# Splitting the experts' weights inside the expert bodies, with the experts ordered by their early counts

## The chip, the cores and the metric

One core of one Trainium2 chip. The metric is the device time of one execution in microseconds (us). Five engines are meant below: PE (TensorE, matrix products), ACT (ScalarE), DVE (VectorE), POOL (GpSimd) and SP (SyncE, which here only issues DMAs and waits).

## The reference

4096 tokens (4 x 1024) of width 256 go through a cross attention (8 heads of 64, 77 context rows), and then through a layer of 8 experts, of which each token takes 2:

```python
x = x + attention(layernorm(x), ctx)           # softmax over 77 keys, 8 heads, then @ Wo + bo
h = layernorm(x)
top_w, top_i = top_k(h @ gate, 2)              # of 8 experts
p = softmax(top_w)
x = x + sum_k p[k] * (silu(h @ w0[e_k]) * (h @ w1[e_k])) @ wo[e_k]
```

w0 and w1 are 256 x 512 per expert, wo is 512 x 256, all in 32-bit floats: 512 KB each.

## The kernel before

Tokens are worked in 32 tiles of 128. Every engine runs the same list of bodies, and a body i does a different stage for different tiles: normalised input of tile i+4 (ACT, L685), its transpose on PE (L1259), high and low 16-bit halves (ACT L662, DVE L862), scores of tile i+1 (PE, L1126 to L1128), their row maximum (DVE L961), eight exponentials (ACT L672), scaling by the sum (POOL L549), transpose of the probabilities (PE L1235, ACT L679), output of tile i-2 (PE L1215). Every second body also chooses the experts of two finished tiles (`pair`): normalisation with a power on POOL (L527), the two largest logits, a rank within each expert by products with masks (PE L1226 to L1229), and four scatters by POOL (L519) that put the two tiles' rows, once for each chosen expert, into the expert's region of a buffer `expert_rows`. Bodies -4 to 11 are straight code, 12 to 27 a rolled loop of four bodies per turn (`A_LOOP`), 28 to 37 straight again.

PE computes with 16-bit halves: a product of 32-bit numbers is three matmuls, high x high, high x low, low x high (`split_product`). The experts' weights must therefore be split too. Per expert they are 3072 columns of 32-bit numbers. They come by three DMAs of 512 KB into a buffer `stage` of one expert's size (L400, L417). Body i splits quarter i: ACT makes `w_hi` (768 columns, L691), DVE in the next body `w_lo` (L854), and SP then loads the next expert over the finished part. So 32 bodies split 32 quarters, all within the attention.

The experts work through 71 tiles of 128 rows (`NF`), each belonging to one expert. Body i of this stage has on PE the down product of tile i-2 (L1126 to L1128, 256 columns) and the up products of tile i+1 (512 columns), on ACT the silu (L711), the high half of the hidden tile (L716) and the weighted output `yo` (L753), on DVE `product` (L987) and `low_half` (L991), on SP the transposing loads (L423 for input rows, L469 for the hidden tile, from the buffer `stage`), on POOL the scatter-add into the output (L576). Bodies 0 to 11 are straight, 12 to 67 rolled (`F_LOOP`), the rest straight.

Which expert and which rows a tile has stands in tables that DVE computes on one partition. The first `NE` = 16 tiles are "early": whole tiles that are already complete after the first 12 pairs (`EARLY`), from `early_steps` in attention bodies 28 to 31. The table of the other 55 comes from `late_steps` in expert bodies 3 to 10; the rolled loop starts behind it. The engines read the tables into registers, four entries per four bodies (`entries`). In expert bodies 5 to 8 SP and ACT also fill the ends of the experts' regions (`fill_pad`), each with a register load.

The first three tiles' up products, products and halves are woven into the attention's bodies 32 to 36 (`TAIL` = 32). PE waits there for 31 split quarters, and for the 32nd before the expert bodies.

Of the kernel before, what the change touches and what calls it, by code (L numbers as in the profile page):

```python
# [5 lines left out]
P = 128  # L6


def xattn_moe(nc, x_in, ctx_in, wq_in, wk_in, wv_in, wo_in, bo_in, gate_in, w0_in, w1_in, w2_in, out):
    f32, f16 = mybir.dt.float32, mybir.dt.float16  # L10
    i32, u32 = mybir.dt.int32, mybir.dt.uint32
# [27 lines left out]
    EARLY, NE = 12, 16  # L39
# [21 lines left out]
    with stack:  # L61
# [82 lines left out]
        def weights(tile, ex, first, n):  # L144

            flat = tile[:, :, :].rearrange("p a n -> p (a n)")
            return flat[:, bass.ds(ex * WE + first, n)]


        taken = {"hi": 0, "lo": 0}  # L150

        def early(where, shape, half=False):

            area = {"hi": w_hi, "lo": w_lo}[where][:, :, :].rearrange("p a n -> p (a n)")
# [43 lines left out]
        yo = x[:, 0:4, :]  # L198

# [6 lines left out]
        eid_f = xn[0:1, 0, 2 * NF:2 * NF + NL]  # L206

        past_1 = xn[0:1, 1, 0:NE * E].rearrange("p (j e) -> p j e", e=E)
        upto_1 = xn[0:1, 0, 2 * NF:2 * NF + E * E].rearrange("p (n m) -> p n m", n=E)
        eid_1, rowj_1, differs_1 = (xn[0:1, 1, NE * E + n * NE:NE * E + (n + 1) * NE] for n in range(3))  # L210
# [3 lines left out]
        differs = prob[0:1, 1, 3 * NL + E * E:4 * NL + E * E]  # L214
# [19 lines left out]
        early_chain early_table early_rows""".split()  # L234
# [33 lines left out]
        TAIL = NT  # L268
        A_FIRST, A_LAST = -4, 2 * (NW - 1) + 7
        A_LOOP = (12, NT - 4)  # L270

        F_FIRST, F_LAST = 0, NF + 1
        F_LOOP = (12, (NF - 3) // 4 * 4)
        assert NE == F_LOOP[0] + 4

        PAD_AT = 5

        def attend(eng, body):
# [6 lines left out]
            def straight(i):  # L285
                def pair(o):
                    w = (i - o) // 2
                    return (w, w % 2) if (i - o) % 2 == 0 and 0 <= w < NW else None

                def part(c):  # L290
                    return divmod(i + c, 4) if 0 <= i + c < 4 * E else None
                body(i, i % 4, lambda c: 0 <= i + c < NT, pair, part)
# [3 lines left out]
            with eng.Fori(A_LOOP[0] // 4, A_LOOP[1] // 4) as ii:  # L296
                for q in range(4):
# [3 lines left out]

                    def part(c, q=q):
                        return ii + (q + c) // 4, (q + c) % 4
                    body(ii * 4 + q, q, lambda c: True, pair, part)
# [74 lines left out]
        def _(sp):  # L379
# [27 lines left out]
            def body(i, q, live, pair, part):  # L407
# [17 lines left out]
            def first_loads():  # L425

                for n in range(2):
                    sp.wait_ge(scattered[n], 16 * 2 * TOPK * EARLY // 2)
# [918 lines left out]
```

## Time and profile before

| | us |
|---|---|
| median of 3 runs | 525.87 |
| lowest and highest | 521.67, 530.8 |
| the profiled execution | 522.97 |
| its span | 521.0 |

The profile shows one execution. Attention's bodies run from about 45 to 222 us, the experts from there to the end. An engine's busy time is the union of its instructions' time; an instruction's duration can overlap its successor's, so the distance between starts is the better price. Text such as `[0.25 <-DVE xT_lo L862]` behind a row is the idle time of the engine before it and the work that ended it; "issue" stands where the profile names no work.

### The profile page before, as it was taken

To read this page: it belongs to the slowest core of one execution; us is meant where nothing else is said; L and a number is where in the kernel's file an instruction comes from. 1 tells how busy PE (TensorE), PEld (TensorE's weight loads), DVE (VectorE), ACT (ScalarE), POOL (GpSimd) and SP (SyncE) were. 2 spreads that over 40 slices of the span, in tenths; PEclk is the share of its full clock that TensorE was granted. 3 is DMA by queue.
4 is the path that set the end of the run, shared out by engine and by line. 5 is a ranking of instruction groups with operands and counts; after the bars stand their busy time and mean duration, and the time that the engine had idled before them with its cause. 6 is when DMAs were issued, how large, how long until landed. Compare 5 with 4: busy or idle time off the path is not lost.

```text
span 521.0 us, 12737 instructions
## 1 busy us (share of the span) xinstructions
PE 481.3 (92%) x2940; PEld 315.6 (61%) x2941; DVE 295.3 (57%) x988; ACT 303.8 (58%) x949; POOL 263.3 (51%) x280
## 2 busy tenths in 40 slices
PE   8879899999999998689899999999999999999991
PEld 4547777777777776455455565565565556555551
DVE  1865799999999999875443333333333333333330
ACT  3555999999998997654334343434434444443440
POOL 9000227888888887766433433343343334344343
PEclk9968999999999999999999999999999999999995
DMA  8940034445543554368997978888888988888873
GB/s 246 313 132 1 0 126 152 135 155 157 185 143 114 172 184 129 91 153 158 211 150 117 141 122 139 133 138 128 126 133 141 138 133 134 126 133 142 129 105 50
DMA packets 159950, 71.86 MB, mean 138 GB/s; under 512 B 128892, under 2 KB 153137, under 8 KB 159921
## 3 DMA queue, kind: packets, MB, share of 16 engines
q1 hardware_dynamic: 135697, 52.66, 44.9%
q0 software_dynamic: 13424, 18.23, 20.4%
q10 hardware_dynamic: 10800, 0.63, 1.6%
q8 instruction: 12, 0.20, 0.1%
q14 instruction: 17, 0.14, 0.1%
HBM read 18.93 MB, written 24.64 MB: 84 GB/s over the span
## 4 chain that ended last, share of the span: by engine, by line
PE 44%; POOL 15%; issue 12%; DMA 8%; SPq 7%; DVE 7%; ACT 6%; POOLq 1%; ACTq 0%; DVEq 0%
PE ps L1126 13%; PE ps L1127 13%; PE ps L1128 13%; POOL expert_rows L519 8%; DMA a_hi<-stage 3%; POOL prob L549 3%; DMA out<-x,note 3%; SPq L469 2%; ACT prob L672 2%; SPq L423 2%; POOL r L527 2%; SPq L329 2%; DVE a_lo L787 1%; PE ps L1174 1%; PE ps L1173 1%
## 5 line engine op out<-in xcount | busy, mean ns | idle before, releaser
L1126 PE MATMUL ps<-w_hi,a_hi 128*128 x568 | 185.5, 327 | 11.0 <-DMA a_hi<-stage 8.2
L576 POOL DMA_INDIRECT out<-x,note x71 | 110.4, 1555 | 163.4 <-DMA out<-x,note 81.6
L1128 PE MATMUL ps<-w_hi,a_hi 128*128 x568 | 185.5, 327 | 0.0
L1127 PE MATMUL ps<-w_lo,a_hi 128*128 x568 | 185.4, 326 | 0.0
L987 DVE SCALAR_TENSOR_TENSOR stage<-ps,stage 128x512 f32<-128x512 f32 x71 | 49.1, 692 | 123.8 <-PE ps L1128 113.0
L716 ACT ACTIVATE stage<-stage 128x512 f16<-128x512 f32 x71 | 44.7, 630 | 97.4 <-DVE stage L987 95.5
L1126 PEld LDWEIGHTS ps<-w_hi,a_hi 128*128 128x128 f16 x568 | 55.6, 98 | 53.8 <-issue 19.0
L1215 PE MATMUL ps<-b_all,pT 128*128 128x264 f32 (+1 forms) x320 | 78.5, 392 | 8.2 <-DVE logit L938 6.5
L672 ACT ACTIVATE prob<-ps,bias 128x77 f32<-128x77 f32 x256 | 79.3, 346 | 10.5 <-DVE bias L965 10.4
L519 POOL DMA_INDIRECT expert_rows<-rows,row_at x64 | 70.9, 1108 | 17.5 <-issue 15.0
L991 DVE TENSOR_TENSOR stage<-stage 128x512 f16<-128x512 f32 x71 | 49.1, 692 | 50.9 <-ACT stage L716 50.9
L1128 PEld LDWEIGHTS ps<-w_hi,a_hi 128*128 128x128 f16 x568 | 55.7, 98 | 36.5
L711 ACT ACTIVATE stage<-ps 128x512 f32<-128x512 f32 x71 | 42.4, 597 | 59.2 <-PE ps L1128 52.9
L1127 PEld LDWEIGHTS ps<-w_lo,a_hi 128*128 128x128 f16 x568 | 55.6, 98 | 34.8
L1215 PEld LDWEIGHTS ps<-b_all,pT 128*128 128x128 f32 x320 | 58.3, 190 | 21.7 <-issue 8.8
L549 POOL TENSOR_TENSOR prob<-prob,rtot 128x616 f32<-128x616 f32 x32 | 39.0, 1219 | 60.3 <-DVE rtot L931 58.7
L672 ACT ACTIVATION_READ_ACCUMULATOR prob<-ps,bias 128x1 f32 x256 | 58.2, 228 | 0.0
L753 ACT ACTIVATE x<-ps,note 128x256 f32<-128x256 f32 x71 | 33.7, 474 | 10.8 <-PE ps L1128 9.6
L1126 PE MATMUL ps<-a_hi,xT_hi 128*128 (+2 forms) x128 | 37.8, 296 | 0.0
L1128 PE MATMUL ps<-a_hi,xT_lo 128*128 (+2 forms) x128 | 37.8, 295 | 0.0
L1127 PE MATMUL ps<-a_lo,xT_hi 128*128 (+2 forms) x128 | 37.8, 295 | 0.0
L854 DVE SCALAR_TENSOR_TENSOR w_lo<-stage,w_hi 128x768 f16<-128x768 f32 (+1 forms) x32 | 30.2, 945 | 1.0 <-PE ps L1128 0.6
(205 smaller groups left out, 605.1 us busy)
## 6 DMA issues: line engine op xcount, KB each, us to landing
stage<-in_L_ffn_w_kernel SPq DMA_DIRECT2D x16, 512.0 KB, 4.3
x<-in_x SPq DMA_DIRECT2D x4, 1024.0 KB, 11.3
stage<-in_L_ffn_wo_kernel SPq DMA_DIRECT2D x8, 512.0 KB
out<-x SPq DMA_DIRECT2D x32, 128.0 KB
expert_rows<-pad SPq DMA_DIRECT2D x11, 136.0 KB, 5.8
a_hi<-expert_rows SPq DMA_TRANSPOSE x71, 3.6
a_hi<-stage SPq DMA_TRANSPOSE x71, 3.4
note<-expert_rows ACTq DMA_DIRECT2D x71, 1.0 KB
```

The source lines that it names most:

```text
L519: nc.gpsimd.indirect_dma_start(xg[:, :], bass.IndirectOffsetOnAxis(ap=row_at[:, wp, tile, k:k + 1], axis=0), rows[:, wp, tile, :], None).t ...
L549: nc.gpsimd.tensor_tensor(prob[:, sl, 0:HL].rearrange("p (h l) -> p h l", h=H), prob[:, sl, 0:HL].rearrange("p (h l) -> p h l", h=H), rtot ...
L576: nc.gpsimd.indirect_dma_start(out[:, :], bass.IndirectOffsetOnAxis(ap=note_u[:, sl, 1:2], axis=0), yo[:, sl, :], None, compute_op=ALU.add ...
L672: last = nc.scalar.activation(prob[:, sl, h * L:(h + 1) * L], ps[:, BS + 2 * sl + b, at:at + L], ACT.Exp, bias=bias[:, sl, h:h + 1], scale ...
L711: nc.scalar.activation(silu, ps[:, FA + sl, :], ACT.Silu, scale=1.0 / SW).then_inc(s["silu_ready"], 1)
L716: nc.scalar.activation(halves[:, sl, 0:F], hid[:, sl, :], ACT.Copy).then_inc(s["hhi_ready"], 1)
L987: v.scalar_tensor_tensor(hid[:, sl, :], ps[:, FB + sl, :], SH / SW, silu, ALU.mult, ALU.mult).then_inc(s["hid_ready"], 1)
L991: v.tensor_tensor(halves[:, sl, F:2 * F], hid[:, sl, :], halves[:, sl, 0:F], ALU.subtract).then_inc(s["hlo_ready"], 1)
L1126: mm(dst, hi, w_hi_, start=first, stop=False)
L1127: mm(dst, hi, w_lo_, start=False, stop=False)
L1128: return mm(dst, lo, w_hi_, start=False, stop=final)
L1215: last = mm(ps[:, BY, 0:DX], pT[:, sl, c * P:(c + 1) * P], b_all[:, bass.ds(b, 1), c, :].rearrange("p a n -> p (a n)"), start=(c == 0), st ...
```

## The change

`EARLY` becomes 10 and `NE` 32. The buffers `w_hi`, `w_lo` and `stage` go. In their place is one buffer of nine regions, each large enough for one expert's unsplit 32-bit weights or for its two halves. SP loads all eight experts unsplit into regions 0 to 7 in attention bodies 4 to 11 (24 DMAs of 512 KB). In bodies 24 and 25 DVE sorts the experts by how many whole tiles each has after ten pairs. The expert in place n is then split from its own region into the one that place n-1 has left (place 0 into region 8). With at least 32 early tiles and the fullest expert first, tile t needs at most place t//4, and PE waits for just so many quarters.

The quarters of places 0 and 1 are split in attention bodies 26 to 29 and 31 to 34 on ACT, one body later on DVE; the other 24 in expert bodies 2 to 25, one each. At the first quarter of a place ACT and DVE each load two registers (source and target region). `silu`, `hid`, `halves` and the small tables now lie in the part of `x` that tiles 4 to 18 leave, so that DVE's sort waits until their stores are done. The tables give PE a region instead of an expert. `A_LOOP` becomes (12, 20) and `F_LOOP` (28, 68): 8 attention bodies and 16 expert bodies more are straight code. DVE's wait for all setup jobs in body 1 goes; SP has it in body 4.

```diff
-    EARLY, NE = 12, 16
+    EARLY, NE = 10, 32
+    FIRST = NE // E
...
-        w_hi = sb("w_hi", [P, E * 4, WPART], f16)
-        w_lo = sb("w_lo", [P, E * 4, WPART], f16)
         WE = 4 * WPART
+        wt = sb("wt", [P, (E + 1) * 2 * WE], f16)
+        w_raw = wt[:, :].bitcast(f32)
+        tab_src = sb("tab_src", [1, E], i32)
+        tab_dst = sb("tab_dst", [1, E], i32)
+        def weights(half, region_n, first, n):
+            return wt[:, bass.ds(region_n * (2 * WE) + (half * WE + first), n)]
+        def unsplit(region_n, first, n):
+            return w_raw[:, bass.ds(region_n * WE + first, n)]
...
-        stage = sb("stage", [P, WE])
-        silu = stage[:, 0:F]
-        hid = stage[:, F:3 * F].rearrange("p (s f) -> p s f", s=2)
-        halves = stage[:, 3 * F:5 * F].bitcast(f16).rearrange("p (s n) -> p s n", s=2)
         yo = x[:, 0:4, :]
+        FREED = 19
+        xf = x[:, :, :].rearrange("p t d -> p (t d)")
+        silu = xf[:, 4 * D:4 * D + F]
+        hid = xf[:, 6 * D:6 * D + 2 * F].rearrange("p (s f) -> p s f", s=2)
+        halves = xf[:, 10 * D:10 * D + 2 * F].bitcast(f16).rearrange("p (s n) -> p s n", s=2)
...
+        SORT = 2 * EARLY + 4
         A_FIRST, A_LAST = -4, 2 * (NW - 1) + 7
-        A_LOOP = (12, NT - 4)
+        A_LOOP = (12, 20)
-        F_LOOP = (12, (NF - 3) // 4 * 4)
+        F_LOOP = (28, (NF - 3) // 4 * 4)
+        SPLIT_A, SPLIT_F = SORT + 2, 2
+        def split_in(a, f):
+            n = a - SPLIT_A if a is not None else f - SPLIT_F + 8
+            if a is not None and n >= 4:
+                n = n - 1 if n > 4 else 32
+            return divmod(n, 4) if (0 <= n < 8 if a is not None else 8 <= n < 4 * E) else None
...
-            w_dst = [stage[:, m * KD * F:(m + 1) * KD * F].rearrange("p (k f) -> p k f", k=k) for m, k in enumerate((KD, KD, KF))]
-            for m in range(3):
-                sp.dma_start(w_dst[m], w_src[m][0]).then_inc(w_loaded[m], 16)
+            def load_weights(ex):
+                for m, k in enumerate((KD, KD, KF)):
+                    sp.dma_start(unsplit(ex, m * KD * F, KD * F).rearrange("p (k f) -> p k f", k=k), w_src[m][ex]).then_inc(w_loaded[m], 16)
...
+                    if isinstance(i, int) and t == FREED:
+                        sp.wait_ge(s["x1_stored"], 16 * FREED)
+                        sp.sem_inc(s["x_freed"], 1)
-                if part(-1) and part(-1)[1] > 0 and (part(3) or not isinstance(i, int)):
-                    ex, quarter = part(-1)
-                    m = quarter - 1
-                    sp.wait_ge(s["w_lo_ready"], ex * 4 + (m + 2))
-                    sp.dma_start(w_dst[m], w_src[m][bass.ds(ex + 1, 1)].rearrange("e p k f -> (e p) k f")).then_inc(w_loaded[m], 16)
...
+                if isinstance(i, int) and i == 4:
+                    sp.wait_ge(s["setup_done_pe"], len(jobs))
+                    sp.wait_ge(s["setup_copied"], sum(by_act))
+                    sp.wait_ge(s["setup_lo"], sum(by_dve))
+                    sp.wait_ge(s["ln1_ready"], 2)
+                if isinstance(i, int) and 4 <= i < 4 + E:
+                    load_weights(i - 4)
...
-                if part(0):
-                    ex = part(0)[0]
-                    for m in {0: (0,), 1: (0, 1), 2: (1, 2), 3: (2,)}[q]:
-                        act.wait_ge(w_loaded[m], ex * 16 + 16)
-                    nc.scalar.activation(one(w_hi, ex * 4 + q), stage[:, q * WPART:(q + 1) * WPART], ACT.Copy, scale=SW).then_inc(s["w_hi_ready"], 1)
+                if isinstance(i, int) and split_in(i, None):
+                    high_weights(*split_in(i, None))
...
+            def high_weights(n, quarter):
+                if n == 0 and quarter == 0:
+                    act.wait_ge(s["sorted"], 1)
+                    for m in range(3):
+                        act.wait_ge(w_loaded[m], 16 * E)
+                if quarter == 0:
+                    need(act, s["w_lo_ready"], 4 * n)
+                    regions[n] = [act.value_load(tab[0:1, n:n + 1], min_val=0, max_val=E) for tab in (tab_src, tab_dst)]
+                src, dst = regions[n]
+                nc.scalar.activation(weights(0, dst, quarter * WPART, WPART), unsplit(src, quarter * WPART, WPART),
+                                     ACT.Copy, scale=SW).then_inc(s["w_hi_ready"], 1)
...
+                if isinstance(i, int) and split_in(None, i):
+                    high_weights(*split_in(None, i))
...
+            def low_weights(n, quarter):
+                dve.wait_ge(s["w_hi_ready"], 4 * n + quarter + 1)
+                if quarter == 0:
+                    regions[n] = [dve.value_load(tab[0:1, n:n + 1], min_val=0, max_val=E) for tab in (tab_src, tab_dst)]
+                src, dst = regions[n]
+                v.scalar_tensor_tensor(weights(1, dst, quarter * WPART, WPART), unsplit(src, quarter * WPART, WPART), SW,
+                                       weights(0, dst, quarter * WPART, WPART), ALU.mult, ALU.subtract).then_inc(s["w_lo_ready"], 1)
-                if isinstance(i, int) and i == 1:
-                    dve.wait_ge(s["setup_done_pe"], len(jobs))
-                if q % 2 == 1 and part(-1):
-                    lower_weights(*part(-1))
+                if q % 2 == 1 and isinstance(i, int) and split_in(i - 1, None):
+                    low_weights(*split_in(i - 1, None))
+                if isinstance(i, int) and SORT <= i < SORT + 2:
+                    sort_steps(i - SORT)
...
+            def sort_steps(n):
+                if n == 0:
+                    dve.wait_ge(s["base_ready"], EARLY)
+                    dve.wait_ge(s["x_freed"], 1)
+                    link2(v.tensor_tensor(full_i[:, :], base[0:1, EARLY % 2, :], region[0:1, :], ALU.subtract))
+                    link2(v.tensor_scalar(full[:, :], full_i[:, :], P.bit_length() - 1, None, ALU.logical_shift_right))
+                    link2(v.scalar_tensor_tensor(fullest[:, :], full[:, :], float(E), iota_e[0:1, :], ALU.mult, ALU.subtract))
+                    link2(v.tensor_tensor(more[:, :, :], all_places(fullest), fullest.unsqueeze(2).to_broadcast([1, E, E]), ALU.is_gt))
+                    link2(v.tensor_reduce(place[:, :], more[:, :, :], AX.X, ALU.add))
+                else:
+                    link2(v.tensor_tensor(is_at[:, :, :], all_places(place), iota_e[0:1, :].unsqueeze(2).to_broadcast([1, E, E]), ALU.is_equal))
+                    v.tensor_tensor(by_place[:, :, :], is_at[:, :, :], all_places(iota_e[0:1, :]), ALU.mult)
+                    v.tensor_tensor(by_place_2[:, :, :], is_at[:, :, :], all_places(full[:, :]), ALU.mult)
+                    v.memset(hr[:, 0:1], 0.0)
+                    link2(v.tensor_tensor(by_place_3[:, :, :], is_at[:, :, :], all_places(region[0:1, :]), ALU.mult))
+                    v.tensor_reduce(es[:, :], by_place[:, :, :], AX.X, ALU.add)
+                    v.tensor_reduce(fs[:, :], by_place_2[:, :, :], AX.X, ALU.add)
+                    link2(v.tensor_reduce(rs[:, :], by_place_3[:, :, :], AX.X, ALU.add))
+                    v.tensor_copy(tab_src[:, :], es[:, :])
+                    link2(v.tensor_scalar(hr[:, 1:E], es[:, 0:E - 1], -float(E), None, ALU.add))
+                    v.tensor_scalar(tab_dst[:, :], hr[:, :], float(E), None, ALU.add).then_inc(s["sorted"], 1)
...
+                elif n == 2:
+                    v.scalar_tensor_tensor(offn[:, :], es[:, :], 2.0, offn[:, :], ALU.mult, ALU.add)
                     v.tensor_tensor(differs_1[:, 1:NE], eid_1[:, 1:NE], eid_1[:, 0:NE - 1], ALU.not_equal)
-                    link2(v.tensor_tensor(past_1[:, :, :], past_1[:, :, :], off[:, :].unsqueeze(1).to_broadcast([1, NE, E]), ALU.mult))
+                    link2(v.tensor_tensor(of_place_1[:, :, :], past_1[:, :, :], off[:, :].unsqueeze(1).to_broadcast([1, NE, E]), ALU.mult))
+                    link2(v.tensor_reduce(rowj_1[:, :], of_place_1[:, :, :], AX.X, ALU.add))
+                    link2(v.tensor_tensor(of_place_1[:, :, :], past_1[:, :, :], offn[:, :].unsqueeze(1).to_broadcast([1, NE, E]), ALU.mult))
+                    link2(v.tensor_reduce(note_1[:, :], of_place_1[:, :, :], AX.X, ALU.add))
                 else:
-                    v.tensor_copy(tab_e[:, 0:NE], eid_1[:, :])
-                    link2(v.tensor_reduce(rowj_1[:, :], past_1[:, :, :], AX.X, ALU.add))
+                    dve.wait_ge(s["xT_ready"], NT)
                     v.tensor_scalar(tab_new[:, 0:NE], differs_1[:, :], 16.0, None, ALU.mult)
-                    link2(v.scalar_tensor_tensor(rowj_1[:, :], iota_j[:, 0:NE], float(P), rowj_1[:, :], ALU.mult, ALU.add))
-                    v.tensor_copy(tab_row[:, 0:NE], rowj_1[:, :])
-                    link2(v.tensor_scalar(rowj_1[:, :], rowj_1[:, :], float(ROW), float(D), ALU.mult, ALU.add))
-                    v.scalar_tensor_tensor(tab_note[:, 0:NE], eid_1[:, :], 2.0, rowj_1[:, :], ALU.mult, ALU.add).then_inc(s["early_table"], 1)
...
             def up(t, q, ex):
                 sl = q % 2
+                if isinstance(t, int):
+                    pe.wait_ge(s["w_lo_ready"], 4 * (min(t // FIRST, E - 1) + 1))
...
-                    pe.wait_ge(s["w_lo_ready"], 4 * E - 1)
+                    pe.wait_ge(s["region_table"], 1)
+                    pe.wait_ge(s["w_lo_ready"], 4 * E)
```

## Rows read from the trace of the kernel before

**Rows 1.** Busy time by stretch: PE, PEld, DVE, ACT, POOL; PEclk, DMA share, GB/s
```profile
60.00:113.00 53.00, 51.54 (x328) 40.75 (x327) 49.97 (x229) 52.06 (x230) 33.91 (x43) 1.00 0.42 137
...
113.00:193.00 80.00, 75.17 (x476) 58.78 (x474) 75.22 (x328) 75.05 (x319) 69.03 (x83) 1.00 0.45 146
...
262.00:500.00 238.00, 235.00 (x1438) 139.71 (x1437) 84.31 (x126) 100.69 (x180) 92.79 (x61) 1.00 0.85 133
```

**Rows 2.** Timeline, DVE (start, duration in us): row maxima of tiles 3, 12, 28, 31
```profile
63.82 0.78 DVE L961 TENSOR_REDUCE top<-ps 128x8 f32<-128x616 f32 x1
...
108.61 0.80 DVE L961 TENSOR_REDUCE top<-ps 128x8 f32<-128x616 f32 x1
...
192.59 0.80 DVE L961 TENSOR_REDUCE top<-ps 128x8 f32<-128x616 f32 x1
...
209.92 0.78 DVE L961 TENSOR_REDUCE top<-ps 128x8 f32<-128x616 f32 x1
```

**Rows 3.** Groups of instructions, 60 to 220 us: the split's two halves
```profile
L691 ACT ACTIVATE w_hi<-stage 128x768 f32 (+1 forms) x31 | 27.4, 885 | 0.0
...
L854 DVE SCALAR_TENSOR_TENSOR w_lo<-stage,w_hi 128x768 f32 (+1 forms) x31 | 29.3, 945 | 0.3
```

**Rows 4.** Timeline, POOL: scatters (L519), scalings (L549); DVE: a low half of a quarter
```profile
96.59 0.94 DVE L854 SCALAR_TENSOR_TENSOR w_lo<-stage,w_hi 128x768 f16<-128x768 f32 x1
...
96.88 1.48 POOL L519 DMA_INDIRECT expert_rows<-rows,row_at  x1 [0.30 <-issue]
...
98.39 1.22 POOL L549 TENSOR_TENSOR prob<-prob,rtot 128x616 f32<-128x616 f32 x1
...
108.50 1.22 POOL L549 TENSOR_TENSOR prob<-prob,rtot 128x616 f32<-128x616 f32 x1
...
222.18 0.96 POOL L519 DMA_INDIRECT expert_rows<-rows,row_at  x1 [0.30 <-issue]
```

**Rows 5.** Waits, 60 to 220 us: total, times, longest
```profile
POOL expert_rows L519 <- issue: 12.3, 52, 0.3
```

**Rows 6.** Timeline, PE: starts of two bodies
```profile
88.56 2.39 PE L1215 MATMUL ps<-b_all,pT 128*128 128x264 f32 x10
...
93.29 2.46 PE L1215 MATMUL ps<-b_all,pT 128*128 128x264 f32 x10
```

**Rows 7.** Timeline, ACT: a high half and what follows it, attention's start
```profile
51.27 0.89 ACT L691 ACTIVATE w_hi<-stage 128x768 f16<-128x768 f32 x1
...
52.00 1.43 ACT L635 ACTIVATE b_all<-ps 128x264 f32<-128x264 f32 x4
```

**Rows 8.** Timeline, DVE: small operations of the early table
```profile
197.16 0.21 DVE L1009 TENSOR_TENSOR xn<-not_after,full 1x64 f32<-1x64 f32 x1
...
202.59 0.27 DVE L1014 TENSOR_TENSOR xn<-iota_j,ends 1x128 f32<-1x128 f32 x1
```

**Rows 9.** Timeline, SP: issue of three loads of 1 MB
```profile
7.96 6.58 SPq L394 DMA_DIRECT2D x<-in_x  x3
```

**Rows 10.** Timeline, ACT, SP and PE, steady expert loop; last, DMA issues
```profile
301.28 1.24 SPq L469 DMA_TRANSPOSE a_hi<-stage  x1
...
304.46 0.47 ACT L753 ACTIVATE x<-ps,note 128x256 f32<-128x256 f32 x1
...
305.96 0.60 ACT L711 ACTIVATE stage<-ps 128x512 f32<-128x512 f32 x1 [1.03 <-PE ps L1128]
...
306.78 0.27 PE L1126 MATMUL ps<-w_hi,a_hi 128*128 x1
...
a_hi<-stage SPq DMA_TRANSPOSE x71, 3.4
```

**Rows 11.** Timeline, ACT: the silu behind four register loads, expert body 8
```profile
257.04 0.60 ACT L711 ACTIVATE stage<-ps 128x512 f32<-128x512 f32 x1 [2.54 <-issue]
```

**Rows 12.** Timeline, DVE: starts of product(2) and product(14)
```profile
233.59 0.69 DVE L987 SCALAR_TENSOR_TENSOR stage<-ps,stage 128x512 f32<-128x512 f32 x1 [1.32 <-ACT stage L711]
...
283.35 0.69 DVE L987 SCALAR_TENSOR_TENSOR stage<-ps,stage 128x512 f32<-128x512 f32 x1 [1.82 <-PE ps L1128]
```

More of the change, by code:

```diff
@@ L138, in xattn_moe @@
         done = sb("done", [1, E])
-        w_hi = sb("w_hi", [P, E * 4, WPART], f16)
-        w_lo = sb("w_lo", [P, E * 4, WPART], f16)
         WE = 4 * WPART
-        def weights(tile, ex, first, n):
-            flat = tile[:, :, :].rearrange("p a n -> p (a n)")
-            return flat[:, bass.ds(ex * WE + first, n)]
+        wt = sb("wt", [P, (E + 1) * 2 * WE], f16)
[6 more added lines that the diff above has]
+            return w_raw[:, bass.ds(region_n * WE + first, n)]
         taken = {"hi": 0, "lo": 0}
         def early(where, shape, half=False):
-            area = {"hi": w_hi, "lo": w_lo}[where][:, :, :].rearrange("p a n -> p (a n)")
+            area = wt[:, {"hi": 0, "lo": E * WE}[where]:{"hi": E * WE, "lo": 2 * E * WE}[where]]
             size = 1
@@ L405, in _, with body @@
             sp.dma_start(out[T:T + P, :], pad[:, 0:D]).then_inc(s["spare_filled"], 16)
-            def body(i, q, live, pair, part):
+            def body(i, q, live, pair):
                 if live(-3):
@@ L521, in scatter, with body @@
                     rows[:, wp, tile, :], None).then_inc(scattered[wp], 16)
-            def body(i, q, live, pair, part):
+            def body(i, q, live, pair):
                 if pair(4):
@@ L655, in _, with body @@
             taking = {-2: batch(0), -1: batch(1), 0: batch(2)}
-            def body(i, q, live, pair, part):
+            def body(i, q, live, pair):
                 if live(2):
@@ L850, in _, with body @@
             stats(range(TX, TX + 4))
-            def lower_weights(ex, quarter):
-                dve.wait_ge(s["w_hi_ready"], ex * 4 + (quarter + 1))
-                v.scalar_tensor_tensor(one(w_lo, ex * 4 + quarter), stage[:, quarter * WPART:(quarter + 1) * WPART], SW,
-                                       one(w_hi, ex * 4 + quarter), ALU.mult, ALU.subtract).then_inc(s["w_lo_ready"], 1)
-            def body(i, q, live, pair, part):
+            regions = {}
+            def low_weights(n, quarter):
[5 more added lines that the diff above has]
+                                       weights(0, dst, quarter * WPART, WPART), ALU.mult, ALU.subtract).then_inc(s["w_lo_ready"], 1)
+            def body(i, q, live, pair):
                 if live(2):
@@ L1206, in _, with body @@
             making = {-4: HEADS[:3], -3: [*HEADS[3:], *batch(0)], -1: batch(1), 0: [*batch(2), *batch(3)]}
-            def body(i, q, live, pair, part):
+            def body(i, q, live, pair):
                 if live(-2):
@@ L1260, in body @@
                     last.then_inc(s["xT_ready"], 1)
-            half = (w_hi, w_lo)
             def of_expert(i, n):
-                return entries(mybir.EngineType.PE, tab_e, i, n, -2, 1, E - 1)
+                return entries(mybir.EngineType.PE, tab_e, i, n, -2, 1, E)
             def up(t, q, ex):
                 sl = q % 2
+                if isinstance(t, int):
+                    pe.wait_ge(s["w_lo_ready"], 4 * (min(t // FIRST, E - 1) + 1))
                 pe.wait_ge(xin_loaded[q], (t - q) * 4 + 16)
@@ L1275, in up @@
                             ps[:, bank + sl, :], gT[:, q, k, :], gT[:, q, KD + k, :],
-                            *(weights(tile, ex, (m * KD + k) * F, F) for tile in half), k == 0, k == KD - 1)
+                            *(weights(half, ex, (m * KD + k) * F, F) for half in range(2)), k == 0, k == KD - 1)
                     last.then_inc(s[ready], 1)
@@ L1287, in fbody @@
                             ps[:, FO + sl, 0:D], hT[:, sl, c, :], hT[:, sl, KF + c, :],
-                            *(weights(tile, ex, 2 * KD * F + c * D, D) for tile in half), c == 0, c == KF - 1)
+                            *(weights(half, ex, 2 * KD * F + c * D, D) for half in range(2)), c == 0, c == KF - 1)
                     last.then_inc(s["down_ready"], 1)
```

133 lines of the change are left out of this document (74 added, 59 removed).

## Prediction

> **What bounds the kernel now.** I read the busy time by stretches first [rows 1]. In the attention's straight bodies (60 to 113 us) and in its rolled loop (113 to 193) PE, DVE and ACT are all busy 94 to 98% of the time, and POOL 64% and 86%; from 262 us on only PE is full. So the experts are bound by PE, and attention is a stage where four engines stand level: taking work from two of them gives only as much as the other two allow.
>
> The second view is the pace, from the starts of the row maxima, one per token tile [rows 2]. Tiles 3 to 12 take (108.61-63.82)/9 = 4.98 us each (straight code); tiles 12 to 28 (192.59-108.61)/16 = 5.25 (rolled code, the same work); the last three (209.92-192.59)/3 = 5.78. A rolled body costs 0.27 us more than a straight one.
>
> The third view is what the weights' split takes there: 0.89 us on ACT and 0.95 us on DVE per tile [rows 3].
>
> The fourth asks what is left when the split is gone. POOL: two softmax scalings of the same phase stand 108.50-98.39 = 10.11 us apart, so POOL does a pair's work at 5.06 us per tile [rows 4]; in front of its scatters it waits at most 0.3 us, 52 times, for nothing but its own issue [rows 5]. One term can shrink: the third scatter of a pair took 1.48 us while a w_lo ran beside its start, and 0.96 us in the tail with none [rows 4]; 0.52 us back per pair makes POOL's floor 9.6 us per pair, 4.8 per tile. PE: its body from 88.56 to 93.29 lasted 4.73 us [rows 6], and every second body adds four short rank products: floor 4.75. With the split gone I take 4.81 straight, POOL's, and 0.25 less for rolled bodies (5.0).
> POOL's stretched scatter is what the Trainium skill describes (SBUF — State Buffer, "SBUF: two separate sides"): a VectorE instruction with two SBUF inputs holds the port pair it shares with GpSimd for the whole instruction, and GpSimd blocks. The trace agrees: w_lo ended at 97.53 and the scatter 0.83 us later. By the rule taken alone, every overlap of the 32 w_lo would come back, 30 us of POOL at most; by the rows it is 0.5 us a pair, and the sum goes by the rows.
>
> **The parts.**
> (a) Start. The first w_hi stand in ACT's stream between xn and the copies that PE waits for; one takes 0.73 us to the next start [rows 7]. Three of them and the dropped wait of DVE for all setup jobs: -2.0 (bounds 0 and -2.7).
> (b) Tiles 3 to 11, straight in both: 9 x (4.98-4.81) = -1.5. (-2.1 at PE's floor, 0 if POOL's scatter doesn't shrink.)
> (c) Bodies 12 to 19, rolled in both: 8 x 0.25 = -2.0 (0 to -3).
> (d) Bodies 20 to 27, now straight: 8 x (5.25-4.81) = -3.5. Against it the sort in bodies 24 and 25 on DVE: 16 small operations, nine of them linked (each waits for the one before), by those of today (0.21 us [rows 8]; the unlinked ones overlap, about 0.12) 9 x 0.22 + 7 x 0.12 = 2.8 us, of which the DVE's freed time hides about half: +1.5. And the first quarters, split in bodies 26 and 27, with two register loads on ACT and two on DVE: +1.4. Sum -0.6.
> (e) Bodies 28 to 31, where DVE is alone at the limit (5.78 us per tile). The tables have 32 entries instead of 16, so their products and sums run over 256 elements. Today 64 elements take 0.21 and 128 take 0.27 [rows 8]; the line through them gives 0.40 for 256. Seven such, two operations more in all: +1.8 us; one w_lo less (-0.95). +1.0.
> (f) The change from attention to experts: four splits on ACT and DVE in bodies 31 to 35, where today one is left. Both engines have waits there, the last two splits stand before product(2): +0.8 (0 to +2).
> (g) Weight loads. 24 of 512 KB are issued in bodies 4 to 11, three per body, ahead of the stores of x. Three loads of 1 MB cost SP 6.58 us when the rings were full [rows 9], so 8 bodies' loads take about 24 x 1.1 to 24 x 2.2 = 26 to 53 us of SP against 40 us for the bodies. SP falls at most some 15 us behind; behind it wait the stores of x1, and only body 22 (about 50 us later) asks for them. POOL's scatters share the DMA engines, but a row buffer is written again two pairs, some 10 us, later. I cost it at 0; uncovered it is rival 3.
> (h) Expert bodies 2 to 25 get one split each. The steady body: ACT's yo follows the high half at 304.46, and the next silu starts at 305.96 after 1.03 us of waiting for PE [rows 10]. A w_hi (0.73) fits into that gap. After the low half follow 3.4 us of transposing DMA [rows 10]; down(18) starts on PE at 306.78 and its transpose was issued at 301.28, so 2.1 us are spare. DVE: product, wait for ACT and low half are about 0.7 each, 2.1 us of 3.90; w_lo's 0.95 fits too. What doesn't fit: in every fourth body (6, 10, 14, 18, 22) ACT and DVE each load two registers. A load of four cost ACT at most 1.3 us: it sat idle 2.54 instead of about 1.0 [rows 11]. Two, 0 to 1.3 each, say 0.9: that body gets 2.1+0.7+0.9+0.9+0.95, about 5 us, 1.1 late, which the spare 2.1 covers and three following bodies win back. In bodies 3 to 10 DVE also makes the late tables (312 elements per long operation, 0.45 us by the line of (e), today's bodies hold one or two), and in 5 to 8 ACT fills pads: there body 6 and body 8 add up to about 3.5 us of lateness, 1.4 more than is spare. The early experts today already take (283.35-233.59)/12 = 4.15 us per tile from product(2) to product(14) [rows 12], so that the spare is partly spent there. +3.0. The loop's entry with its waits for the last tables, now at body 28 when all is long there, gives 0.8 back. +2.2.
> Sum: -2.0-1.5-2.0-0.6+1.0+0.8+0+2.2 = -2.1 us. Of the profiled execution (522.97) that makes 520.9. The median of the runs shown lies 2.9 us above that execution and gives 523.8. Between the two bases I state 522.
>
> **Rule that speaks for straight code.** The trace has 0.27 us per tile between rolled and straight attention bodies [rows 2]. The Trainium skill (Runtime: NRT & Kernel Launch, "Instruction fetch mechanics") says that a taken branch outside the fetched window stops the sequencer, while straight code streams. By that rule alone the 8 bodies taken out of the attention's loop and the 16 out of the experts' would gain 24 x 0.27 = 6.5 us; but in the experts PE covers it, since PE is full (235.0 of 238 us) through the rolled expert bodies [rows 1], so the sum takes the first 8 alone.
>
> **Rivals.**
> 1. Everything is covered (faster). PE's floor 4.75 holds for bodies 3 to 27 and sort, splits and register loads vanish in ACT's and DVE's freed time: 9 x 0.23 + 16 x 0.50 = 10.1, start 2.2, experts 0: -12 us, about 511 to 513. For it: PE shows no long wait in the straight bodies. Against it: POOL needs 9.6 us per pair. Chance 0.14.
> 2. The expert bodies turn from PE-bound to a chain ACT-DVE (slower). Place: bodies 2 to 25. If the register loads and w_lo are not hidden, each of the bodies 3 to 10 takes about 4.9 and the register bodies 5.5: 8 x 1.0 + 4 x 1.6 = 14, and (f) at its bound +2: with the attention's -4.1 net +12 us, 534. It decides from the point where a body's lateness exceeds the spare 2.1 us and isn't won back before the next register body. Against it: 24 bodies have 24 x 0.6 us to win back. Chance 0.10.
> 3. The bulk of loads slows scatters and with them attention by about 1 us a tile for eight tiles: +8-2, 529. Against it: 10 us of cover. Chance 0.06.
> 4. The change doesn't do what it says for time: POOL's pair stays at 10.1 us, so (b) and (c) give 0 and attention only gets the straight bodies: about 526. Chance 0.20.
> The forecast itself (517 to 525) has 0.50.
>
> **The numbers.** A measurement of this kernel can tell about 2% from no change. The likeliest case, rival 3, rival 4 and the forecast lie within 2%. Faster by over 2% holds most of rival 1: 0.13. Slower by over 2% holds rival 2 and a bit of 3: 0.09. Same: 0.78. The range reaches from rival 1 (512) to the lower half of rival 2 (532).
>
> **What would show it.** Row maxima: tiles 3 to 12 at 4.8 us, 12 to 20 at 5.0, 21 to 28 near 4.9; POOL with no gap in the loop and its third scatter at 1.0 us, ACT and DVE under 90% busy. The maxima of tiles 29 to 31 still at 5.8 to 6.1. DMA share near 1 from about 78 to 130 us. In the experts w_hi between the high half and yo, and waits of PE for the transposed hidden tile near bodies 6 to 10 that total 1 to 3 us more than now. If PE waits in bodies 12 to 25 too, (h) was wrong; if POOL shows waits on DVE in the loop at a pace under 4.8, rival 1 was right.

## Result and profile after

The changed kernel takes 534.52 us (median of 21 runs, 528.04 to 540.09) against 522.64 (21 runs, 520.21 to 530.8): 1.0164 times the time before, 95% interval 1.0134 to 1.0195. The prediction was 522.0 with a range of 512 to 532. The time is outside the range, and the kernel is slower where no change was forecast; the rise of 1.6% lies within the 2% that the chances call "same". Here and below, a ratio and its interval compare the faster executions of each kernel alone, and a median in us counts all of them; by the medians the rise is 2.3%.

The tables below go by a second profile of the changed kernel (span 532.8 us, before 521.0). In the first one (span 538.3) the granted clock was low in the first 50 us, as its page's clock row shows, and the first row maximum came at 55.37 instead of 45.40; that is no part of the change.

```profile
PEclk7568999999999999999999999999999999999996
```

The stages, as distances between the starts of the same instruction in both kernels (row maxima of attention tiles, then `product` of expert tiles), in us:

| step of the prediction | before | after | forecast | measured |
|---|---|---|---|---|
| (a) tiles 0 to 3 | 18.59 | 17.59 | -2.0 | -1.0 |
| (b) 3 to 12 | 44.79 | 42.95 | -1.5 | -1.8 |
| (c) 12 to 20 | 41.90 | 40.23 | -2.0 | -1.7 |
| (d) 20 to 28 | 42.08 | 41.83 | -0.6 | -0.3 |
| (e) 28 to 31 | 17.33 | 18.84 | +1.0 | +1.5 |
| (f) maximum 31 to product(2) | 23.67 | 25.56 | +0.8 | +1.9 |
| (h) product(2) to (34) | 129.08 | 143.17 | +2.2 | +14.1 |

Attention and the change to the experts win 1.4 us instead of 4.3; the experts lose 14.1 instead of 2.2. In the first profile (h) is 138.39, so +9.3. From product(34) on both kernels keep the same pace (141.82 and 141.10 us to product(70)).

Busy time by stretch in the second profile, columns as in [rows 1]:

```profile
60.00:113.00 53.00, 52.93 (x338) 42.56 (x337) 43.21 (x226) 46.52 (x220) 34.95 (x45) 1.00 0.83 298
...
113.00:193.00 80.00, 76.04 (x488) 59.69 (x487) 66.24 (x348) 69.15 (x318) 64.91 (x86) 1.00 0.23 82
...
262.00:500.00 238.00, 227.50 (x1375) 133.91 (x1374) 99.37 (x144) 107.91 (x193) 91.36 (x58) 0.99 0.85 130
```

In attention DVE falls from 94% to 82% and ACT from 98% to 88% (60 to 113 us) while PE fills up. In the experts DVE gains 15 us and ACT 7, far from full (42 and 45%), but PE loses 7.5 us of its 235.0: something there is late, not overloaded. The row of PE's waits says for what (total, times, longest); the first line is the kernel before, the second the changed one:

```profile
PE ps L1126 <- DMA a_hi<-stage: 8.2, 10, 2.4
...
PE ps L1217 <- DMA a_hi<-x: 18.6, 13, 4.0
```

Attention's row maxima answer to [rows 2], POOL's rows to [rows 4]:

```profile
62.99 0.80 DVE L1012 TENSOR_REDUCE top<-ps 128x8 f32<-128x616 f32 x1
...
105.94 0.78 DVE L1012 TENSOR_REDUCE top<-ps 128x8 f32<-128x616 f32 x1
...
95.03 0.96 POOL L551 DMA_INDIRECT expert_rows<-rows,row_at  x1 [0.30 <-issue]
96.01 1.24 POOL L581 TENSOR_TENSOR prob<-prob,rtot 128x616 f32<-128x616 f32 x1
...
105.61 1.22 POOL L581 TENSOR_TENSOR prob<-prob,rtot 128x616 f32<-128x616 f32 x1
```

The third scatter is 0.96 us long (1.48 before), a pair takes 105.61-96.01 = 9.60 us, and tiles 3 to 12 take 42.95/9 = 4.77 us each. The prediction had 0.96, 9.6 and 4.81. But PE is busy 52.93 of the first 53.00 us above, and POOL need not be the engine that holds this pace. From 63 to 82 us POOL waits for DVE (for `rtot`, the reciprocal of a tile's sums) while PE is full:

```profile
POOL prob L581 <- DVE rtot L982: 10.9, 4, 3.5
...
63.00:82.00 19.00, 18.98 (x123) 15.38 (x122) 14.64 (x80) 16.77 (x80) 7.32 (x11) 1.00 0.64 218
```

The row maxima of tiles 4 and 6 already stand 9.60 us apart there, and those of 6 and 8, 8 and 10, 10 and 12 stand 9.55, 9.58 and 9.59 us apart, the later ones without such waits of POOL.

Where the experts lose: a body with a place's first quarter, by the timeline of ACT and DVE. L1040 is the product (14 and 15), L762 and L1044 the two halves of the hidden tile, L751 and L908 the two halves of a weight quarter.

```profile
289.68 0.69 DVE L1040 SCALAR_TENSOR_TENSOR x<-ps,x 128x512 f32<-128x512 f32 x1 [0.57 <-PE ps L1219]
...
290.58 0.63 ACT L762 ACTIVATE x<-x 128x512 f16<-128x512 f32 x1 [1.60 <-DMA a_hi<-x]
291.25 0.69 DVE L1044 TENSOR_TENSOR x<-x 128x512 f16<-128x512 f32 x1 [0.87 <-ACT x L762]
292.27 0.84 ACT L751 ACTIVATE wt<-wt  x1 [1.06 <-issue]
...
295.10 0.96 DVE L908 SCALAR_TENSOR_TENSOR wt<-wt  x1 [3.16 <-issue]
295.97 0.68 DVE L1040 SCALAR_TENSOR_TENSOR x<-ps,x 128x512 f32<-128x512 f32 x1
...
298.33 0.96 DVE L908 SCALAR_TENSOR_TENSOR wt<-wt  x1 [0.29 <-ACT wt L751]
299.21 0.68 DVE L1040 SCALAR_TENSOR_TENSOR x<-ps,x 128x512 f32<-128x512 f32 x1
```

ACT ends the high half of the hidden tile at 291.21 and starts its quarter 1.06 us later: two register loads. It ends that at 293.11. Only then does DVE's wait for it end, and DVE starts its own two loads: its quarter begins at 295.10, 1.99 us after ACT's end, having idled 3.16. Product 15 comes 295.97-289.68 = 6.29 us after product 14; the next body without loads takes 299.21-295.97 = 3.24, only 0.66 less than the 3.90 of the full pace. In that body, without loads, DVE's quarter starts 0.27 us after ACT's ends (298.33 after 298.06), so that about 1.7 of the 1.99 us are DVE's two loads. Over the whole kernel DVE sits idle 23.9 us before its 32 low halves, 18.6 of them as "issue" (groups by line, the profile of the same run):

```profile
L908 DVE SCALAR_TENSOR_TENSOR wt<-wt x32 | 30.7, 961 | 23.9 <-issue 18.6 <-ACT wt L751 3.4 <-DVE prob L1185 0.3
```

The second loss is beside the rolled loop, which now starts at body 28. Products 26 to 34 take 34.93 us where 8 x 3.90 = 31.2 is the full pace: 3.7 us. In body 28 ACT and POOL sit idle for nothing that the profile names, and PE does so for 1.55 us behind the loop's first turn of four bodies:

```profile
349.78 1.57 POOL L608 DMA_INDIRECT out<-x,note  x1 [4.35 <-issue]
...
350.36 0.60 ACT L757 ACTIVATE x<-ps 128x512 f32<-128x512 f32 x1 [3.57 <-issue]
...
367.46 0.28 PE L1217 MATMUL ps<-wt,a_hi 128*128 x1 [1.55 <-issue]
```

Product 28 comes 6.11 us after product 27, but the next two win most of that back (2.38 and 3.22 us); most of what stays lost is in products 31 to 33, which take 4.24, 5.05 and 5.72 us.

### The profile page after: what moved, and what is told of

It reads as the page before. It is cut to its first block, busy times and chain, and to the rows that moved or that the text cites. A ratio compares the mean times of both kernels' runs of the same rounds, so it can differ in the third digit from the quotient of the medians.

```text
span 538.3 us, 12450 instructions
## 1 busy us (share of the span) xinstructions
PE 492.2 (91%) x2940; PEld 320.1 (59%) x2941; DVE 301.0 (56%) x1013; ACT 303.0 (56%) x949; POOL 259.5 (48%) x280
## 4 chain that ended last, share of the span: by engine, by line
PE 39%; POOL 13%; DVE 12%; issue 12%; DMA 10%; ACT 5%; SPq 4%; DVEq 2%; ACTq 2%; POOLq 1%
PE ps L1217 11%; PE ps L1218 11%; PE ps L1219 11%; POOL expert_rows L551 6%; DMA a_hi<-x 5%; DMA out<-x,note 3%; POOL prob L581 2%; POOL r L559 2%; DVE x L1040 2%; PE ps L1265 2%; ACT prob L704 2%; PE ps L1264 2%; ACT x L762 2%; DVEq L906 1%; SPq L356 1%
## 5 line engine op out<-in xcount | busy, mean ns | idle before, releaser
L1217 PE MATMUL ps<-wt,a_hi 128*128 x568 | 186.7, 329 | 19.3 <-DMA a_hi<-x 15.9
L1218 PE MATMUL ps<-wt,a_hi 128*128 x568 | 186.8, 329 | 0.0
L1219 PE MATMUL ps<-wt,a_hi 128*128 x568 | 186.4, 328 | 0.0
L762 ACT ACTIVATE x<-x 128x512 f16<-128x512 f32 x71 | 44.7, 629 | 104.4 <-DVE x L1040 99.7
L1040 DVE SCALAR_TENSOR_TENSOR x<-ps,x 128x512 f32<-128x512 f32 x71 | 49.0, 690 | 87.1 <-PE ps L1219 81.9
L1217 PEld LDWEIGHTS ps<-wt,a_hi 128*128 128x128 f16 x568 | 55.9, 98 | 63.5 <-issue 28.3
L1044 DVE TENSOR_TENSOR x<-x 128x512 f16<-128x512 f32 x71 | 49.2, 693 | 50.8 <-ACT x L762 50.8
L1219 PEld LDWEIGHTS ps<-wt,a_hi 128*128 128x128 f16 x568 | 56.1, 99 | 35.9 <-issue 0.3
L1218 PEld LDWEIGHTS ps<-wt,a_hi 128*128 128x128 f16 x568 | 55.8, 98 | 36.3
L757 ACT ACTIVATE x<-ps 128x512 f32<-128x512 f32 x71 | 42.2, 594 | 40.9 <-PE ps L1219 36.3
L908 DVE SCALAR_TENSOR_TENSOR wt<-wt x32 | 30.7, 961 | 24.3 <-issue 19.1
L1217 PE MATMUL ps<-a_hi,xT_hi 128*128 128x316 f16 (+2 forms) x128 | 37.9, 296 | 0.0
L1219 PE MATMUL ps<-a_hi,xT_lo 128*128 128x316 f16 (+2 forms) x128 | 37.9, 296 | 0.0
L1218 PE MATMUL ps<-a_lo,xT_hi 128*128 128x316 f16 (+2 forms) x128 | 37.8, 296 | 0.0
```

The costliest lines, as they stand in the source:

```text
L757: nc.scalar.activation(silu, ps[:, FA + sl, :], ACT.Silu, scale=1.0 / SW).then_inc(s["silu_ready"], 1)
L762: nc.scalar.activation(halves[:, sl, 0:F], hid[:, sl, :], ACT.Copy).then_inc(s["hhi_ready"], 1)
L1040: v.scalar_tensor_tensor(hid[:, sl, :], ps[:, FB + sl, :], SH / SW, silu, ALU.mult, ALU.mult).then_inc(s["hid_ready"], 1)
L1044: v.tensor_tensor(halves[:, sl, F:2 * F], hid[:, sl, :], halves[:, sl, 0:F], ALU.subtract).then_inc(s["hlo_ready"], 1)
L1217: mm(dst, hi, w_hi_, start=first, stop=False)
L1218: mm(dst, hi, w_lo_, start=False, stop=False)
```

## The experiments

The changed kernel was run again beside the first two experiments, unedited.

> The changed kernel as it is, for a profile beside the others on the same chip. All theories: 1.01 to 1.02 of the kernel before. If the first profile's later start of attention (first row maximum at 55 us instead of 45) belongs to the change, it stands here too; if it is the clock of that one execution, the first maximum stands near 45 to 47 us.

Measured: 1.0216 (1.0137 to 1.0295), 532.91 us. Its profile is the one above; (h) is +14.1 here and +9.3 in the first profile, so the stage itself varies by some 5 us, and a part of the reason stands in the last section.

**DVE's register loads beside ACT's.** Same loads, but DVE makes them before it waits for ACT's half:

```diff
-                dve.wait_ge(s["w_hi_ready"], 4 * n + quarter + 1)
                 if quarter == 0:
+                    dve.wait_ge(s["sorted"], 1)
                     regions[n] = [dve.value_load(tab[0:1, n:n + 1], ...) for tab in (tab_src, tab_dst)]
+                dve.wait_ge(s["w_hi_ready"], 4 * n + quarter + 1)
```

> DVE loads a place's two registers before it waits for ACT's high half, not after. Theory A (the register loads of ACT and DVE stand one behind the other on the chain product, high half, low half, w_hi, w_lo, and this stalls PE): the wait of 2 to 3.6 us before the first w_lo of a place falls by about 1.5 us, the six register bodies of the expert stage get shorter by as much, PE's waits for the transposed hidden tile shrink: 3 to 6 us faster than the changed kernel. Rival B (the 24 splits' own work is too much for the chain, whatever the registers): under 1 us. Rival C (the loss is in the straight code and the later loop entry): nothing.

Measured: 1.006 (1.0015 to 1.0105), 529.95 us; products 2 to 14 take 51.04 us (57.28 in the profile above, 53.09 in the changed kernel's first), 14 to 26 take 48.59 (50.96 and 50.16). DVE's wait in a register body:

```profile
294.65 0.96 DVE L909 SCALAR_TENSOR_TENSOR wt<-wt  x1 [2.05 <-ACT wt L751]
```

It still idles 2.05 us, but for ACT, where it was 3.16 for its own issue, and its quarter now starts 0.28 us after ACT's ends. Between 1.0164 and 1.006 lies 1.0%, 5 us. That the two pairs of loads stood one behind the other is thus a real part of the loss; how large a part isn't shown, as the two intervals leave 0.3 to 1.8% and the ten executions reach from 523.4 to 533.02 us.

**All loads ahead of the experts.** A place's target is the region that the place before it has left, so one load per place does, for places 0 and 1 too; the six for places 2 to 7 stand behind the attention's last body, on ACT and on DVE:

```diff
+            def load_place(n):
+                regions[n] = [dve.value_load(tab_src[0:1, n:n + 1], ...), regions[n - 1][0] if n else E]
...
             attend(dve, attend_body)
+            for n in range(2, E):
+                load_place(n)
```

> Every split stays, but ACT and DVE load one register per place instead of two (the target of place n is the source of place n-1), and those of places 2 to 7 all at once between their last attention body and their first expert body. Theory A: the expert bodies 2 to 25 run at 3.90 us with only small waits of PE, minus 6 to 8 us there; six loads cost 2 to 4 us once in the transition: in sum 3 to 6 us faster than the changed kernel. Rival B: not faster, as the split's 1.7 us per body remain. Rival C: not faster.

Measured: 1.0148 (1.0098 to 1.0197), 530.02 us. Products 14 to 26, in bodies now without any load, take 46.80 us for 12 tiles, 3.90 each: full pace with a split quarter in each. But product(0) to (2) takes 15.59 us (12.52 before this edit), and 2 to 14 takes 54.17, for products 2 and 3 come late (9.89 us between products 1 and 2, 6.72 to the next). The loads weren't made cheaper, only moved to a place where nothing covers them. The edit didn't bring the 3 to 6 us that were expected, but it answers the question: the split's own work costs the steady bodies nothing.

**No splits in the expert bodies.** The 24 are left out with their loads; every expert tile multiplies by the weights of place 0, and PE no longer waits for the quarters that are missing. So part of the computation is missing, and its time says what the splits cost in the bodies.

```diff
-                if isinstance(i, int) and split_in(None, i):
-                    high_weights(*split_in(None, i))
...
-                if isinstance(i, int) and split_in(None, i):
-                    low_weights(*split_in(None, i))
```

> The changed kernel without the 24 splits and the register loads in the expert bodies; so that PE has finite numbers to read, every tile uses the weights of the first place (the output is not the reference's; the amount of work on PE, the tables and the loops stay). Theory A or B (register loads, or the splits' work): expert products 2 to 14 fall from 53 to 57 us to about 50, 14 to 26 from 51 to 46.8, so 7 to 10 us faster than the changed kernel. Rival C (straight code and loop entry carry the loss): under 3 us. Products 26 to 34 show the loop entry by itself; I expect 34 to 35 us as now, against 31.2 at full pace.

Measured: 0.9994 (0.9958 to 1.0029), 522.67 us. Products 2 to 14 take 49.84 us, 14 to 26 take 47.87, but 26 to 34 still 34.92.

The whole kernel is back at the time before once splits and loads are gone together; the 3.7 us beside the loop stay.

**One load per place, between the quarters.** All 24 splits stay, and `load_place` is that of the kernel with all loads ahead. Place 2 is loaded behind the attention, place n+1 at the end of ACT's and DVE's body with the third quarter of place n, two bodies before it is used:

```diff
             attend(dve, attend_body)
+            load_place(2)
...
                     low_weights(*split_in(None, i))
+                    if split_in(None, i)[1] == 2 and split_in(None, i)[0] + 1 < E:
+                        load_place(split_in(None, i)[0] + 1)
```

> All splits stay. One register per place and engine instead of two (the target of place n is the source of place n-1), loaded two bodies before its first use, behind the last work of ACT's and DVE's body, where both wait for PE. Theory A: products 14 to 26 in 46.8 to 47.5 us, 2 to 14 in 50 to 51, no jump of 3 us between products 0 and 2: 5 to 9 us faster than the changed kernel, about as fast as the kernel before. Rival B (the splits' own work): 14 to 26 stays above 48.5.

Measured: 0.9993 (0.9939 to 1.0047), 523.51 us, the same as without any split. Products 2 to 14 take 49.48 us, 14 to 26 take 46.80. The same body as above, between products 14 and 15, now takes 284.60-280.70 = 3.90 us instead of 6.29, with its first quarter in it, and PE's waits for the transposed hidden tile are at 8.7 us (18.6 in the changed kernel):

```profile
280.70 0.69 DVE L1053 SCALAR_TENSOR_TENSOR x<-ps,x 128x512 f32<-128x512 f32 x1 [0.58 <-PE ps L1235]
...
283.07 0.96 DVE L921 SCALAR_TENSOR_TENSOR wt<-wt  x1 [0.29 <-ACT wt L756]
284.60 0.69 DVE L1053 SCALAR_TENSOR_TENSOR x<-ps,x 128x512 f32<-128x512 f32 x1 [0.58 <-PE ps L1235]
...
PE ps L1233 <- DMA a_hi<-x: 8.7, 6, 2.3
```

This settles the main point: splitting 24 quarters in the expert bodies costs nothing that these runs can tell (0.9993 with them, 0.9994 without); four loads in line (two on ACT, then two on DVE) in front of six of them made the kernel slower. How much of the gain comes from the better place and how much from half the number of loads isn't separated. Two rows more belong here. In attention, tiles 20 to 28 take 40.76 us instead of 41.83, for place 0 needs one load less on each engine there too (though the same bodies took 41.38 in another profile of unchanged attention code, further down). And products 26 to 34 take 32.30 us with the same rolled loop, 1.1 over the full pace and not 3.7.

**Weight loads spread out.** In the kernel just shown, the loads of four experts in bodies 4, 6, 8 and 10 and of the other four in bodies 20 to 23, instead of eight in a row in 4 to 11. It tests (g).

> Kernel e4, with the experts' unsplit weights loaded in every second body from 4 to 10 and in bodies 20 to 23, instead of bodies 4 to 11. If the bulk of loads costs the attention nothing (the prediction's part g): row maxima 3 to 12 in 42.8 us as in e4. If it does: shorter by 0.5 us or more, and 20 to 28 longer.

Measured, in one execution: tiles 3 to 12 in 42.84 us, against 42.81 with all loads in a row, and 12 to 20 and 20 to 28 in 40.17 and 40.79 (40.15 and 40.76). Its time, 531.45 us, says nothing, since the clock was low at its start and the first maximum came at 54.09. The bulk loads cost the attention nothing. Products 26 to 34 take 34.93 us here, though the experts' code is the same as in the kernel with 32.30.

```profile
71.69 0.80 DVE L1027 TENSOR_REDUCE top<-ps 128x8 f32<-128x616 f32 x1
...
114.53 0.78 DVE L1027 TENSOR_REDUCE top<-ps 128x8 f32<-128x616 f32 x1
```

**The experts' loop written out**, in the changed kernel:

```diff
-            with eng.Fori(F_LOOP[0] // 4, F_LOOP[1] // 4) as ii:
+            for i0 in range(F_LOOP[0], F_LOOP[1], 4):
```

> The changed kernel with the experts' rolled loop written out as straight bodies, nothing else. If the entry of the loop at body 28 costs the 3.5 us by which products 26 to 34 stand over the full pace, they take about 31.5 us and the kernel gets 3 to 4 us faster. If the stall comes from something else there (late tables, queues), they stay near 35.

Measured: 1.0124 (1.0025 to 1.0222), 527.41 us. Products 26 to 34 take 31.20 us:

```profile
334.87 0.69 DVE L1040 SCALAR_TENSOR_TENSOR x<-ps,x 128x512 f32<-128x512 f32 x1 [0.57 <-PE ps L1219]
...
366.07 0.69 DVE L1040 SCALAR_TENSOR_TENSOR x<-ps,x 128x512 f32<-128x512 f32 x1 [1.82 <-PE ps L1219]
```

The 3.7 us are gone, and 34 to 70 stays as it was (140.53 against 141.10): the loop costs near its start, hardly per turn. What the trace shows in body 28 is not that cost, for in straight code the idle time is still there:

```profile
344.01 0.60 ACT L757 ACTIVATE x<-ps 128x512 f32<-128x512 f32 x1 [3.40 <-issue]
```

Product 28 comes 5.94 us after product 27 (6.11 rolled), and products 29 and 30 win all of it back. The difference is in products 31 to 33, all at 3.90 us here. The whole time doesn't show the gain, as the intervals around 1.0124 and 1.0164 overlap widely.

**The kernel before with eight more straight bodies in attention**, `A_LOOP = (12, 20)` and nothing else:

> The kernel before with only the attention's loop shortened to bodies 12 to 19 (8 bodies more in straight code). By the prediction's part (d) the bodies 20 to 27 go from 5.25 to 4.98 us: 2 us faster than the kernel before, 0.996. If straight code gives nothing when the split stays: 1.000.

Measured: 0.9926 (0.9855 to 0.9998), 525.89 us. Tiles 20 to 28 take 40.06 us, 2.02 less than before, 0.25 per tile. The stage shows this, the whole time hardly: the median of the ten executions is above the 523.79 us of the kernel before beside them, and the interval almost reaches 1. The stage's two ends:

```profile
156.19 0.80 DVE L961 TENSOR_REDUCE top<-ps 128x8 f32<-128x616 f32 x1
...
196.25 0.80 DVE L961 TENSOR_REDUCE top<-ps 128x8 f32<-128x616 f32 x1
```

**Both mends in the changed kernel** (loads between the quarters, experts' loop written out):

> The changed kernel with both mends: registers loaded ahead as in e4, and the experts' loop written out as in e5. Theory A with the loop entry as the second cost: products 14 to 26 in 46.8 us, 26 to 34 in 31.2, the whole some 5 us faster than the kernel before in the profile's stages, a ratio of 0.985 to 0.995. If the loop entry's cost was already gone in e4 (32.3 us there): like e4, 0.995 to 1.0.

Measured: 0.9951 (0.9911 to 0.9992), 519.95 us. Products 26 to 34 take 31.24 us as expected, but 14 to 26 take 48.54 and not 46.8.

**The kernel before with both loops' cost taken out**: `A_LOOP = (12, 20)` and the experts' loop written out, with the splits where they were.

> The kernel before with eight more attention bodies and all expert bodies in straight code; no split is moved. If straight code is worth by itself what e6 and e5 showed (2.0 us in the attention, the entry of the experts' loop about 2 us): 0.990 to 0.994, and then about as good as e7, so that moving the splits brings nothing of its own. If moving the splits is worth the 3 to 4 us of the attention's stages: e7 is faster than this one by 1 to 3 us.

Measured: 0.989 (0.9853 to 0.9928), 518.67 us, the lowest median of all. Products 2 to 14 take 48.19 us (49.76 before); 26 to 34 take 31.20, but they took 31.28 before. The kernel with both mends is not faster than this one, as it would be if moving the splits brought 1 to 3 us of its own; the two intervals overlap.

## Why the prediction was wrong

**(a) to (c)** came out nearly in size, but not by the step that was given for them. The prediction took POOL's floor, 4.81 us per tile, with PE's 4.75 just below it. POOL's scatter did shrink by the forecast 0.52 us and its pair does take 9.60; yet tiles 4 to 6 keep the same pace while POOL waits, and PE is full. PE's floor is enough to explain the pace, and that two floors 0.06 us apart give nearly the same number is luck. (a) gave half of its forecast: three high halves at 0.73 us [rows 7] make the 2.0 nearly alone, and they didn't all come back.

**(d)** has three terms. The straight bodies' 2.0 is confirmed by itself (the kernel before with `A_LOOP` alone). By the same edit the rest, freed DVE and ACT against the sort and the first quarters, cost 41.83-40.06 = 1.8 us; the prediction's terms for it give 8 x (5.0-4.81) = 1.5 gained and 2.9 lost, 1.4 in all. With one load per place instead of two it cost 40.76-40.06 = 0.7, so about 1 us of it was most likely register loads. **(e)** and **(f)** were undersized by 0.5 and 1.1, inside the bounds written for (f). Together attention's gain came to 1.4 us, not 4.3.

**(g)** held for the attention.

**(h)** is the step that failed, in two of its terms. First the register loads: "Two, 0 to 1.3 each, say 0.9", in a body of "about 5 us, 1.1 late". The terms written there, 2.1+0.7+0.9+0.9+0.95, add up to 5.55, 1.65 late; and the bound came from a load of four on ACT (idle 2.54 instead of about 1.0, which is 1.5 and not 1.3) and was taken over to DVE. Measured over the six places in the second profile: 0.60 to 1.06 us for two loads on ACT, and DVE's quarter 1.55 to 2.57 us after ACT's end (1.99 in the body shown, about 1.7 of them loads), one behind the other, since DVE's stand behind its wait for ACT's half. The body shown takes 6.29 us and is 2.4 late, more than the spare 2.1. The next two win back 0.66 and 0.47, and product 18 is late again (5.22 us) before the next load comes. So the lateness wasn't covered and reached PE, most of all in the early bodies, where DVE also makes the late tables: products 2 to 14 lose 7.5 us, 14 to 26 lose 2.9.

Second the loop's start, forecast at -0.8: products 26 to 34 lose 3.65 us (31.28 before, 34.93 after). The 0.8 was to come back from the loop's start in the kernel before, at body 12. Products 10 to 18 did stand 2.0 us over the full pace there, but not because of the loop: they took 33.16 us rolled and 33.21 written out.

The rule on taken branches was weighed and its second half set aside, because PE is full in the expert bodies. The trace agreed for the steady turns (141.10 rolled, 140.53 straight over 36 tiles), but not for products 26 to 34: 31.20 us straight, 34.93 rolled in the changed kernel and 32.30 rolled in the one with loads between the quarters. The Trainium skill (Runtime: NRT & Kernel Launch, "Instruction fetch mechanics") lets straight code stream and stops the sequencer at a taken branch whose target is outside the fetched window; the trace agrees with 2.02 us less for eight straight attention bodies, and with a loss that stands behind the first turn of the experts' loop, though no run shows a fetch as its cause. As whole kernels, 0.989 with both loops cut stands against 0.9926 with the attention's alone, and these intervals overlap.

**Rival 2** (534 us, chance 0.10) is what happened: its place, bodies 2 to 25, its chain of ACT and DVE, and its point of decision, lateness that isn't won back before the next register body. Its price of "all bodies 3 to 10 at 4.9" is not what the rows show; the register bodies and what follows them carry it. That its 534 meets the measured 534.52 is partly luck: (a) to (e) sum to -5.1 and not to the -4.1 it uses, 3.7 us of the loss stand beside the loop, which it doesn't name, and (h) is +14.1 in one profile and +9.3 in the other. Rival 1 was right that PE's floor holds in tiles 3 to 12, and fell because sort, splits and loads didn't vanish. Rival 4 fell with POOL's 9.60, rival 3 with the spread loads.

What stays open: what the engines wait for in body 28 and behind the loop's first turn (the profile names nothing), why the same loop cost 3.7 us in one kernel and 1.1 in another, and why products 14 to 26 take 46.80 us in one kernel and 48.54 in another (loads between the quarters, with the loop rolled and written out) that differ in nothing there.

## What to carry to other kernels

A register load from a table on chip is not a small instruction: price it by its own rows on the engine that does it, and place it where that engine is early, not behind a wait for another engine that has just done the same. A filled-in body whose engines are each half empty can still be late, when the additions stand in one chain; count along the chain and not by engine. When two engines' floors lie close together, a right pace doesn't tell which of them held it; look for waits of either. Moving work out of a stage bound by four engines gave 4.5 us in (a) to (c) and cost 5.2 around it (1.8 in (d) without its straight code, 1.5 in (e), 1.9 in (f)); with the loads between the quarters it was 4.7 against 4.5. The straight code that came along was the gain, and it works without the move.

## What the runs showed of the hardware beyond that

Twice PE ran at the lower clock after it had waited. In the changed kernel PE waits 3.97 us for the transposed tile and goes on at half the clock, the 1.2 GHz level, for 3.4 us; granted clock is the column behind POOL's:

```profile
272.18 0.28 PE L1217 MATMUL ps<-wt,a_hi 128*128 x1 [3.97 <-DMA a_hi<-x]
...
270.00:280.00 10.00, 7.82 (x41) 4.66 (x42) 4.96 (x9) 3.83 (x7) 3.55 (x2) 0.83 0.87 148
...
273.00:274.00 1.00, 1.00 (x6) 0.75 (x5) 0.96 (x4) 0.52 (x1) 1.00 (x1) 0.50 1.10 211
```

Each such window of 10 us loses at most 0.17 x 10 = 1.7 us on top of the wait. This profile has two of them between 240 and 280 us (the other is 240 to 250), the first profile of the same kernel one (250 to 260), the kernel before and the one with loads between the quarters none there (that one has a window at 0.84 from 220 to 230 us). The length of the wait alone doesn't decide it: the drop near 245 us followed a wait of 2.19 us, and after one of 2.35 us, at 252.42, the clock stayed at full speed. It explains a part (1.7) of the 5 us by which the two profiles of (h) differ, and here it made lateness on ACT and DVE dearer than the wait itself: up to 1.7 us more behind the 3.97.
